# Transfers of an attention and expert kernel's front in another order, and on two queues

### What does this kernel compute?

```python
def reference(x, w_atten, w_proj, gate_w, w1, w2, w3, sw1, sw2, sw3, c, wmod):   # x (4, 256, 256), f32
    mod = (silu(c) @ wmod).reshape(4, 6, 1, 256)
    sa, ca, ga, sb, cb, gb = (mod[:, j] for j in range(6))
    ga, gb = sign(ga) * maximum(|ga|, 0.25), sign(gb) * maximum(|gb|, 0.25)
    h = layernorm(x) * (1 + ca) + sa
    q, k, v = split(h @ w_atten.T)          # 16 heads of 16
    att = softmax(causal(rope(q) @ rope(k).T / 4))
    x = x + ga * ((att @ v) @ w_proj.T)
    h = layernorm(x) * (1 + cb) + sb
    mask = top 2 of softmax(h @ gate_w.T)   # 8 experts
    y = sum_e mask_e * ((silu(h @ w1_e.T) * (h @ w3_e.T)) @ w2_e.T)
    y = y + (silu(h @ sw1.T) * (h @ sw3.T)) @ sw2.T
    return x + gb * y
```

### What was edited?

Nothing that is computed changes, only when and from which queue it is issued. Stack 1 of the first batch is issued by ScalarE instead of SyncE. SyncE issues six clears ahead of the first batch's stacks instead of nine, and the other eleven come from ScalarE, at steps -2, 0, 2 and so on. The second parity's constant rows, the load of the projection weights and the store of the modulations come behind stack 0. The split of the projection and gate weights moves from step -13 to step 2, the first seven weight parts from steps -5, 3, ... 43 to 6, 12, ... 42. The row maxima start at step -11 instead of -13, `m_turn0` at -3 instead of -5, and in the second batch `qk_turn1` and the stacks are placed some steps later.

```diff
--- before.py
+++ after.py
@@ -63,10 +63,10 @@
             "stack0": -20, "stack1": -15}
 FRONT_FIRST = {"stats": -28, "norm": -28, "h_turn": -26, "qkv0": -24, "qk_turn0": -23, "qkv1": -22, "qk_turn1": -20,
                "stack0": -20, "stack1": -19}
-FRONT_SECOND = {"stats": -39, "norm": -36, "h_turn": -35, "qkv0": -31, "qk_turn0": -28, "qkv1": -27, "qk_turn1": -26,
-                "stack0": -25, "stack1": -20}
-MAXIMA = -13
-MAXIMA_AT = {"m_turn0": -5, "m_turn1": 5}
+FRONT_SECOND = {"stats": -39, "norm": -36, "h_turn": -35, "qkv0": -31, "qk_turn0": -28, "qkv1": -27, "qk_turn1": -24,
+                "stack0": -24, "stack1": -23}
+MAXIMA = -11
+MAXIMA_AT = {"m_turn0": -3, "m_turn1": 5}
 BACK_AT = {"y_out0": 10, "y_out1": 18, "spread": 18, "y_turn0": 19, "n_turn0": 22, "y_turn1": 23, "proj0": 24,
            "n_turn1": 24, "proj1": 27, "stats": 28, "norm": 29, "h2_turn": 31, "gate": 33, "g_turn": 34, "route": 34,
            "rank": 36, "send0": 38, "send1": 38, "send2": 41, "send3": 39}
@@ -112,18 +112,18 @@
 LAST = JOBS + NJOBS + 3
 
 
-SETTLE = FRONT_FIRST["stack1"] + 6
+SETTLE = 2
 PAD = 4
 PADS = -(-XS_TILES // PAD)
 
 
-EARLY_CLEAR = 9
-CLEAR_AT = range(0, 2 * (PADS - EARLY_CLEAR), 2)
+EARLY_CLEAR = 6
+CLEAR_AT = range(-2, 2 * (PADS - EARLY_CLEAR) - 2, 2)
 
 
 def part_at(n):
 
-    return -5 + 8 * n if n < EARLY_W else STEPS * B + 1 + 2 * (n - EARLY_W)
+    return 6 + 6 * n if n < EARLY_W else STEPS * B + 1 + 2 * (n - EARLY_W)
 
 
 def pieces(step):
@@ -376,6 +376,17 @@
             queue.dma_start(xs[lo * P:(lo + tiles) * P, :].rearrange("(j p) n -> p j n", p=P),
                             padrow.unsqueeze(1).to_broadcast([P, tiles, ROW])).then_inc(S["xs_clear"], 16)
 
+        def stack(queue, b, c):
+
+            queue.wait_ge(S["t_free"], T_TURN["front", "qk_turn1", b] + 1)
+            if b >= 2:
+
+                queue.wait_ge(S["st_full"], HEADS * (b - 2) + PAIRS * (c + 1))
+            for j, which, order in ((c, 0, Q_STACK), (2 + c, 1, K_STACK)):
+                for s, part in enumerate(order):
+                    queue.dma_start(unit(which, b, c)[D * s:D * (s + 1), :].bitcast(F32),
+                                    qk_p[part][:, j * T:(j + 1) * T].bitcast(F32)).then_inc(stack_sem[b % 2][c], 16)
+
         block = ctx.enter_context(nc.Block())
 
         @block.sync
@@ -407,15 +418,12 @@
             fixed_rows(0)
             for n in range(EARLY_CLEAR):
                 clear(sp, n)
-            fixed_rows(1)
 
             def late_loads():
 
                 sp.wait_ge(S["mod_done"], 2)
                 sp.dma_start(wproj_raw, wproj.rearrange("(k p) n -> p k n", p=P)).then_inc(S["ld_proj"], 16)
 
-                sp.wait_ge(S["mod_ready"], 2)
-                sp.dma_start(mods[:, :], mod4[:, :]).then_inc(S["mods_stored"], 16)
             def load_part(n):
 
                 if n == 0:
@@ -425,27 +433,20 @@
                 src, dst, _ = part_views(n)
                 sp.dma_start(dst, src).then_inc(S[f"ld_part{n % 2}"], 16)
 
-            def stack(b, c):
-
-                sp.wait_ge(S["t_free"], T_TURN["front", "qk_turn1", b] + 1)
-                if b >= 2:
-
-                    sp.wait_ge(S["st_full"], HEADS * (b - 2) + PAIRS * (c + 1))
-                for j, which, order in ((c, 0, Q_STACK), (2 + c, 1, K_STACK)):
-                    for s, part in enumerate(order):
-                        sp.dma_start(unit(which, b, c)[D * s:D * (s + 1), :].bitcast(F32),
-                                     qk_p[part][:, j * T:(j + 1) * T].bitcast(F32)).then_inc(stack_sem[b % 2][c], 16)
 
             for step in STEPS_ALL:
                 for stage, name, b in pieces(step):
                     if name == "stack0":
-                        stack(b, 0)
-                    if name == "stack1":
-                        stack(b, 1)
+                        stack(sp, b, 0)
+                        if b == 0:
+                            late_loads()
+                            fixed_rows(1)
+                            sp.wait_ge(S["mod_ready"], 2)
+                            sp.dma_start(mods[:, :], mod4[:, :]).then_inc(S["mods_stored"], 16)
+                    if name == "stack1" and b:
+                        stack(sp, b, 1)
                     if name == "settle":
                         load_part(0)
-                    if (stage, name, b) == ("front", "stack1", 0):
-                        late_loads()
                     if name in ("m_turn0", "m_turn1"):
 
                         c = int(name[-1])
@@ -620,6 +621,7 @@
                         nc.scalar.copy(qk_p[0][:, :].rearrange("p (j q) -> p j q", j=4)[:, :, t * P:(t + 1) * P],
                                        TB[:, :].rearrange("p (j q) -> p j q", j=4)).then_inc(S["qk_hi"], 1)
                         if key == ("front", "qk_turn1", 0):
+                            stack(act, 0, 1)
 
                             for j in range(2):
                                 act.wait_ge(S["mod_done"], j + 1)
```

### What does the profiler show before the change?

How to read it: one execution, slowest core, us unless ns; L and a number is a source line. 1 busy time by engine, 2 the same in 40 slices (tenths; PEclk the granted TensorE clock), 3 DMA queues, 4 the chain that set the end, 5 groups by cost and what they waited for, 6 DMA issues and landing times.

```text
span 314.6 us, 5527 instructions
## 1 busy us (share of the span) xinstructions
PE 234.9 (75%) x1709; PEld 191.9 (61%) x1709; DVE 193.3 (61%) x565; ACT 114.7 (36%) x283; POOL 68.9 (22%) x88
## 2 busy tenths in 40 slices
PE   5979108559799489976988685498697999999800
PEld 2643105249587377855676473488696899999700
DVE  3484400764657367867676453687776877776346
ACT  1212000113235323534355253345554456565400
POOL 2030100101011101110510320017240244444563
PEclk9599756955779879979899797599689999999965
DMA  6999898199626990079322122214136233340083
GB/s 217 286 240 334 163 122 104 47 156 169 223 87 200 141 163 0 23 106 117 127 79 88 27 92 60 74 57 119 60 98 160 57 103 120 110 132 32 2 274 126
DMA packets 31227, 38.51 MB, mean 122 GB/s; under 512 B 4169, under 2 KB 26058, under 8 KB 31200
## 3 DMA queue, kind: packets, MB, share of 16 engines
q1 hardware_dynamic: 25488, 30.07, 45.9%
q10 hardware_dynamic: 3840, 3.86, 3.9%
q0 software_dynamic: 1872, 4.23, 3.9%
HBM read 16.60 MB, written 14.86 MB: 100 GB/s over the span
## 4 chain that ended last, share of the span: by engine, by line
PE 46%; DVE 18%; SPq 15%; DMA 8%; issue 6%; ACT 4%; POOL 1%; ACTq 0%; DVEq 0%; POOLq 0%
PE ST L1053 10%; SPq L376 5%; PE Y L1053 4%; SPq L403 4%; PE A L1053 4%; SPq L436 4%; PE Y L1110 3%; PE SQ L1096 3%; DMA wstage<-in_wproj 3%; PE ST L1075 2%; PE TB L1053 2%; DVE rowmax L857 2%; PE ST L1022 2%; PE SQ L1235 2%; PE BB L1053 2%
## 5 line engine op out<-in xcount | busy, mean ns | idle before, releaser
L857 DVE TENSOR_REDUCE rowmax<-SQ 128x2 f32<-128x256 f32 (+1 forms) x64 | 34.7, 552 | 37.5 <-PE SQ L1096 37.2
L594 ACT ACTIVATE PR<-ST 128x384 f32<-128x384 f32 x64 | 31.0, 490 | 40.5 <-PE ST L1075 39.9
L1092 PE MATMUL SQ<-mask_b,ident_b 128*128 128x256 bf16 x64 | 21.0, 329 | 24.6 <-DMA arena_lo<-qk_lo 20.6
L1096 PE MATMUL SQ<-arena_lo,arena_hi 65*128 65x256 f32 (+1 forms) x128 | 33.7, 354 | 0.0
L1075 PE MATMUL ST<-arena_hi,arena_lo 67*128 67x256 f32 (+1 forms) x128 | 30.2, 321 | 0.0
L554 POOL DMA_INDIRECT ys<-V,target x23 | 22.4, 974 | 26.6 <-DVE target L1005 22.6
L529 POOL TENSOR_TENSOR ra<-ra,rb 128x256 f32<-128x256 f32 x8 | 7.8, 969 | 85.1 <-DVE rb L902 85.1
L1096 PEld LDWEIGHTS SQ<-arena_lo,arena_hi 65*128 65x128 f32 x128 | 24.8, 240 | 0.1
L517 POOL DMA_INDIRECT xs<-rows,slot x16 | 16.6, 1036 | 37.9 <-DVE slot L824 34.1
L1075 PEld LDWEIGHTS ST<-arena_hi,arena_lo 67*128 67x128 f32 x128 | 22.5, 220 | 1.4
L1092 PEld LDWEIGHTS SQ<-mask_b,ident_b 128*128 128x128 bf16 x64 | 7.0, 110 | 26.4 <-DMA arena_lo<-qk_lo 21.1
(11 more groups left out here) (234 smaller groups left out, 662.3 us busy)
## 6 DMA issues: line engine op xcount, KB each, us to landing
wstage<-in_w SPq DMA_DIRECT2D x14, 352.0 KB
xs<-gb_bc SPq DMA_DIRECT2D x9, 520.0 KB, 8.6
xs<-gb_bc ACTq DMA_DIRECT2D x7, 520.0 KB, 4.2
PR<-xs SPq DMA_DIRECT2D x19, 130.0 KB, 2.1
arena_hi<-qk_hi SPq DMA_DIRECT2D x16, 128.0 KB, 5.2
arena_lo<-qk_hi SPq DMA_DIRECT2D x16, 128.0 KB, 6.2
spread<-mods SPq DMA_DIRECT2D x4, 384.0 KB
wstage<-in_wmod SPq DMA_DIRECT2D x1, 1024.0 KB, 6.6
```

The costliest lines, as they stand in the source:

```text
L594: nc.scalar.activation(PR[:, n % PSLOTS, :], ST[n % 2][:, 0:3 * P], ACT.Exp, scale=D ** -0.5)\
L857: VE.tensor_reduce(rowmax[:, t, col:col + 2], src, AX.X, ALU.max).then_inc(S["sq_free"], 1)
L1092: M(bk[:, :, t * P:(t + 1) * P], ident_b[:, :], mask_b[:, :].unsqueeze(1).to_broadcast([P, 2, P]), start=True, stop=False, skip_group_chec ...
L1096: last = M(bk[:, e, 0:(t + 1) * P], unit(0, b, c)[0:Q_ROWS, at + t * P:at + (t + 1) * P], unit(1, b, c)[0:Q_ROWS, at:at + (t + 1) * P], st ...
```

### What were the times without the change?

| | us |
|---|---|
| median of 3 runs | 314.56 (313.83 to 314.81) |
| the profiled execution | 316.44, span 314.6 |
| TensorE busy | 234.9 (75%) |
| VectorE busy | 193.3 (61%) |
| ScalarE busy | 114.7 (36%) |
| GpSimd busy | 68.9 (22%) |
| DMA on SyncE's queue, share of 16 engines' span | 45.9% |
| DMA on ScalarE's queue | 3.9% |
| a clear: issue on ScalarE (median), issue to landing (least, median, most) | 0.38; 3.0, 7.7, 10.2 |
| TensorE busy from 236 to 296 us (jobs) | 57.87 of 60 |
| mean granted clock of TensorE | 0.844 |

### What was expected?

The prediction took no engine to bound the front, only late stacks and VectorE's split stall; the expert phase, full on TensorE, stays. 314.6 - 15 - 2.5 + 3 was given as 299.6 us: predicted 300, 8 in 10 between 293 and 309.

### What happened to the run time?

Slower: a run takes 8.3% more time than it did.

The changed kernel took 341.03 us (median of 4 runs, 338.09 to 343.03) against 314.69 us before (median of 4 runs, 313.83 to 322.24): ratio 1.0825, 95% interval 1.0725 to 1.0925, 26 us slower. Now and then an execution is some per cent longer with no change in the kernel, like the 322.24 us above, and every ratio here is worked out without such runs. The profiled execution took 343.03 us, its span is 341.1 us.

A forecast was written before the change was run, and what follows sets the result against it.

The forecast's parts named there:

- the tighter distance from maxima to keys (three steps instead of five): Attention loop: a cost given back, perhaps 3 us together with the split, one weight part and three more clears.
- The slower side that was named: Attention loop and front: ten 520 KB clears delay maxima rows and stacks, stack 0 lands late: 317 us; slower 0.05.
- the forecast 3.9 us: Second batch's front: ScalarE issues six transfers of 0.6 us each ahead of its copies, making that front later.
- 314.6 - 15 - 2.5 + 3: Whole kernel: old time, less 15 us at first key step and 2.5 at third batch's queries, plus 3 given back.
- the 6.6 us taken as TensorE's wait for the third batch's stack: Third batch's queries: start two steps later behind their stacks, where TensorE waited 6.6 us; 2 to 3 us gained.
- 8 were forecast: First query, at query step -11: put near 40 us, where TensorE had idled until 48.4 us.
- 15 us forecast: First key step: near 56 us instead of 70.8 us, allowing 16 us from query step -11 near 40 us.
- the forecast lost about half a microsecond on balance: After the first key step: 2.5 us gained at the third batch's queries, perhaps 3 us given back in the loop.

### Why was the prediction wrong?

The prediction: 300 us, because the first batch's operand stacks (the halves of q and k, put together in SBUF by transfers of 128 KB) would leave SyncE at 25 us and no longer hold back TensorE, and VectorE would no longer stand 5.6 us at the split of the projection weights in two halves. Measured: 341.03 us against 314.69 us.

**The main cause.** The change moves the row maxima two steps (positions in the program's order) later, from step -13 to -11 of their batch, and with them their two row transfers, which TensorE needs for the second pass of scores (the key steps), from -5 to -3. On SyncE, which issues everything in program order, these rows thereby fall behind the operand stacks of the next batch. They then wait for things that they don't need: for the next batch's `qk_lo` (in two of three cases), for the issue of six or twelve stack transfers, and for those stacks' data. Ahead of the first three batches' key steps the rows were ready 4.5, 7.7 and 6.0 us before SyncE issued them, and TensorE started 6.4, 6.0 and 4.6 us after the issue. TensorE stands idle 12.1, 10.5 and 7.5 us there, 30.1 us in all against 1.9 us before. The fourth batch has no next one, and its rows cost no wait. With nothing altered but the steps of the later batches' stacks, so that they come behind the rows, the changed kernel took 313.77 us, 27.3 us less and 0.984 times the kernel before. The two numbers of the maxima alone, put into the kernel before, made it 352.5 us, 1.114 times as long. The change with the maxima and the second batch's table left as before took 312.81 us, 0.985 times the kernel before.

Of the 26.5 us by which the profiled span grew, waits for rows and for stacks together account for 12.1 us (28.2 more and 16.1 less). TensorE was also busy 7.7 us longer for the same matmuls, in part behind such a wait: between key steps 16 and 27 the granted clock was 0.73 instead of 0.87, and 177 matmuls took 25.40 instead of 20.87 us. The other idle time was not split.

**The step that failed.** The prediction priced the later maxima as "the tighter distance from maxima to keys (three steps instead of five)", perhaps 3 us together with other things. In its place the runs showed 28.2 us more of waits for the rows, and the three steps were not what cost them: with the stacks behind the rows, and still three steps, TensorE started the first key step 1.40 us after SyncE had issued the last row, after a wait of 2.6 us, and did not wait at key steps 16 and 32. What counted was which transfers stand ahead on the same queue. The tables of the diff show it without any trace: with the change stack 0 of the third batch is at step 12 and the second batch's rows are at step 13, where they had been at step 11. For the first batch the second batch's table adds to it: its stack 1 moves three steps earlier, from -20 to -23 (the description of the change says that the stacks come later, which holds for stack 0 alone), and stands at step -7, ahead of the rows. The prediction did not work this order out.

**The slower side that was named.** It was clears of a DRAM buffer, 520 KB each, holding back rows and stacks within the loop, and stack 0 landing late behind six clears, 317 us. For the rows the mechanism was the wrong one: with ScalarE's clears moved away from the first two of these waits the kernel still took 341.24 us, and those waits lost only 0.75 and 1.5 us. What held back the rows was stacks and program order. That stack 0 would land late was right, as the next paragraph shows.

**The stacks' landing.** The prediction had the first batch's first stack (stack 0) issued from 25.3 us and the first query (the first matmul of the pass that gives the maxima) bound by the second batch's front (its norm, projection and rotation), near 40 us. It was issued at 24.93 us as said, but landed for the first query only at 43.77 us, 18.8 us later; before the change it had been 11.6 us (36.83 to 48.40 us). The stack transfer issued at 28.96 us took 14.76 us to land. From 31 to 44 us the DMA engines were full (share 1.16 and 1.17; the times of all packets are added up, so it can pass 1) and yet moved 126 and 138 GB/s, where they had moved 334 GB/s from 25 to 31 us before the change. The first row is of the kernel before, in a stretch in which SyncE issued nothing but stack transfers, the others of the changed kernel:

```profile
37.00:44.00 7.00, 0.00 (x0) 0.00 (x0) 0.00 (x0) 0.00 (x0) 0.00 (x0) 0.50 0.81 114
```

```profile
31.00:37.00 6.00, 3.35 (x16) 2.19 (x16) 4.60 (x10) 1.57 (x4) 0.00 (x0) 1.00 1.16 126
37.00:44.00 7.00, 0.89 (x6) 0.66 (x7) 0.91 (x3) 0.21 (x1) 0.96 (x1) 0.82 1.17 138
```

(Stretch, length, busy time of PE, PEld, DVE, ACT, POOL, granted clock, DMA share, GB/s.) So stacks of 128 KB, from SBUF to SBUF, moved slowly even with nothing else issued beside them, 114 GB/s. What made the landing 7 us longer still was not tried: the last of the six clears was issued from 21.5 us on and none landed in under 7.2 us, so they were still in flight beside the stack until 28.7 us at least (267 GB/s from 25 to 31 us); stack 1 travelled beside stack 0 on the second queue; and the projection weights and two 256 KB transfers of constant rows came right behind. The Trainium skill says in "DMA: Bandwidth & Descriptors", section "Issuing engines are not separate DMA queues", that transfers begun on several engines run on the same 16 DMA engines and interleave, and that only issue time is saved. This trace agrees: the last transfers of the two stacks took 14.8 us to land on SyncE's queue and 13.3 us on ScalarE's, side by side; twelve transfers on two queues were issued within 5.6 us (24.93 to 30.58) instead of 9.1 us on one, and TensorE still waited for the landing until 43.77 us. ScalarE paid 5.6 us for its six issues, not the forecast 3.9 us.

**Two small slips.** The terms of the sum, 314.6 - 15 - 2.5 + 3, give 300.1 us and not 299.6, which changes nothing. And the 6.6 us taken as TensorE's wait for the third batch's stack are the time in which one of its transfers landed; TensorE itself stood 4.58 us:

```profile
109.94 0.39 PE L1092 MATMUL SQ<-mask_b,ident_b 128*128 128x256 bf16 x1 [4.58 <-DMA arena_lo<-qk_lo]
```

**What held.** The stall at the projection split went, and the first query came 4.6 us earlier, though 8 were forecast. With the stacks behind the rows the first key step came at 59.31 us, 11.5 us earlier than before, against 15 us forecast. Of those 11.5 us only 4.1 us are left at key step 63 (182.99 against 187.12 us), where the forecast lost about half a microsecond on balance. The trace of that run shows one piece: `qk_turn1` of the third batch stands in the same step as the turn of the second batch's maxima, both need the PSUM bank TB, and key step 14 comes 3 us nearer to its old time there (2.3 us again at step 30). With the maxima left at their old steps, so that this turn stands two steps earlier, nothing is lost there: key steps 13 and 14 both come 7.46 us earlier than in the kernel before. The rows of the run with the stacks behind the maxima rows:

```profile
88.83 0.40 DVE L741 TENSOR_TENSOR m_lo<-TB,m_hi 8x256 fp32r<-8x256 f32 x1
89.28 1.12 PE L1142 MATMUL TB<-ident_f,ra 128*128 128x128 f32 x4 [1.15 <-DVE m_lo L741]
```

This is read from the traces and was not tried by itself, and the other pieces of the 7.4 us stay open. So even without the fault the time would have been 311 to 314 us, above the range of 293 to 309 us, and no better than with the maxima left where they were (312.81 us).

### What carries over to other kernels?

When a piece is moved in a schedule, write out for every in-order issuer which pieces it now passes or falls behind, with their own waits; a small transfer that a busy engine needs must stand ahead of large ones for later work. Moving two small transfers behind large ones cost 7 to 12 us each time here (six or twelve large ones, and what they waited for themselves), and 27 us in all were repaired by two table rows. Price a transfer by what its own kind moved (114 GB/s alone, 126 to 138 GB/s in a mix here), not by the best rate of other traffic (334 GB/s).

### What did the runs show of the hardware?

- Two row transfers of 8 KB let TensorE start 1.40 us after their issue when no stack stood ahead of them, 3.3 and 5.5 us after it behind six stack transfers, and 6.42 us after it behind twelve on the same queue.
- 128 KB transfers from SBUF to SBUF moved 114 GB/s with no other issue beside them (37 to 44 us of the kernel before), at a DMA share of 0.81.
- Six transfers of 128 KB took ScalarE 5.65 us to issue (24.93 to 30.58 us) while SyncE issued six of its own. Six on SyncE took 3.8 us later (53.42 to 57.24 us), but also 5.2 us in the kernel before with no other queue issuing (36.83 to 42.07 us), one issue of them 2.01 us. Clears of 520 KB took ScalarE 0.38 us each (median), and SyncE 1.1 to 3.9 us each in the kernel before.
